# A graph layer on 8 cores: adjacency rows stored at multiples of 4096 bytes

**Profile.** How to read it: one execution, slowest core, us unless ns; L and a number is a source line. 1 busy time by engine, 2 the same in 40 slices (tenths; PEclk the granted TensorE clock), 3 DMA queues, 4 the chain that set the end, 5 groups by cost and what they waited for, 6 DMA issues and landing times.

```text
span 180.6 us, 2412 instructions; the slowest of 8 cores (178.6 to 180.6 us)
## 1 busy us (share of the span) xinstructions
PE 167.3 (93%) x896; PEld 140.9 (78%) x896; DVE 143.4 (79%) x147; ACT 110.9 (61%) x105; POOL 0.7 (0%) x6
## 2 busy tenths in 40 slices
PE   6659979999996899999899996999999999999994
PEld 5548858788885888887688885788888888888883
DVE  3258997789999779666779991998779899997692
ACT  3143848498668365635586865466566787776650
POOL 1000000000000000000000000000000000000000
PEclk9966999999999999999999999999999999999999
DMA  4999999999999999999999999999999999999922
GB/s 130 239 309 334 338 330 324 339 334 350 337 339 343 330 339 348 321 326 322 343 350 327 345 350 340 312 330 351 341 348 311 336 317 328 341 299 336 346 108 86
DMA packets 10459, 56.79 MB, mean 314 GB/s; under 512 B 1184, under 2 KB 1728, under 8 KB 6992
## 3 DMA queue, kind: packets, MB, share of 16 engines
q1 hardware_dynamic: 10448, 56.64, 94.0%
HBM read 56.00 MB, written 0.64 MB: 314 GB/s over the span
## 4 chain that ended last, share of the span: by engine, by line
DMA 48%; PE 37%; DVE 4%; SPq 4%; issue 3%; ACT 3%; DVEq 0%
DMA a_ring<-adj_blocks 36%; PE sums L480 33%; DMA item_ring<-item_groups 11%; PE h_ps L473 4%; DVE low_ring L392 3%; ACT high_ring L329 2%; SPq L296 2%; DVE h_low L384 1%; ACT user_t L361 1%; SPq L303 1%; SPq L302 0%; SPq L286 0%; SPq L299 0%; DVE xo L401 0%; SPq L298 0%
## 5 line engine op out<-in xcount | busy, mean ns | idle before, releaser
L392 DVE TENSOR_TENSOR low_ring<-a_ring,high_ring 128x1250 fp32r<-128x1250 f32 (+3 forms) x81 | 111.3, 1410 | 21.9 <-ACT high_ring L329 21.6
L329 ACT ACTIVATE high_ring<-a_ring 128x1250 fp32r<-128x1250 f32 (+3 forms) x81 | 94.8, 1206 | 53.8 <-DMA a_ring<-adj_blocks 53.7
L480 PE MATMUL sums<-high_ring,h_high 128*128 128x512 f32 (+1 forms) x234 | 60.6, 366 | 3.8 <-ACT high_ring L329 3.8
L480 PE MATMUL sums<-low_ring,h_high 128*128 128x512 f32 (+1 forms) x234 | 59.2, 361 | 2.1 <-DVE low_ring L392 2.0
L480 PE MATMUL sums<-high_ring,h_low 128*128 128x512 f32 (+1 forms) x234 | 59.3, 360 | 0.0
L480 PEld LDWEIGHTS sums<-high_ring,h_high 128*128 128x128 f32 x234 | 39.1, 193 | 11.0 <-issue 4.8
L480 PEld LDWEIGHTS sums<-low_ring,h_high 128*128 128x128 f32 x234 | 38.7, 192 | 11.0 <-DVE low_ring L392 4.2
L480 PEld LDWEIGHTS sums<-high_ring,h_low 128*128 128x128 f32 x234 | 39.0, 193 | 7.1
L473 PE MATMUL h_ps<-first,item_ring 128*128 128x128 f32 x144 | 18.2, 277 | 3.3 <-DMA item_ring<-item_groups 3.3
L473 PEld LDWEIGHTS h_ps<-first,item_ring 128*128 128x128 f32 x144 | 17.0, 192 | 4.3 <-issue 3.9
L377 DVE TENSOR_TENSOR h_sum<-h_ps,first 128x768 f32<-128x768 f32 x13 | 12.4, 954 | 8.1 <-PE h_ps L473 8.0
(11 more groups left out here) (31 smaller groups left out, 18.6 us busy)
## 6 DMA issues: line engine op xcount, KB each, us to landing
a_ring<-adj_blocks SPq DMA_DIRECT2D x27, 1250.0 KB, 21.2
a_ring<-adj_blocks SPq DMA_DIRECT2D x18, 625.0 KB, 9.4
item_ring<-item_groups SPq DMA_DIRECT2D x12, 384.0 KB, 20.8
a_ring<-adj_blocks SPq DMA_DIRECT2D x6, 512.0 KB, 7.8
xr<-x_rows SPq DMA_DIRECT2D x1, 640.0 KB, 11.6
first<-first_cols SPq DMA_DIRECT2D x1, 528.0 KB, 3.5
out<-xo SPq DMA_DIRECT2D x2, 256.0 KB, 2.2
a_ring<-adj_blocks SPq DMA_DIRECT2D x1, 339.0 KB, 7.0
```

Of the source, the lines that this page charges most:

```text
L329: nc.scalar.activation(ring(high_ring, HIGH_UNITS, i), raw(i), ACT.Copy).then_inc(high_done, 1)
L392: nc.vector.tensor_tensor(ring(low_ring, LOW_UNITS, i), raw(i), ring(high_ring, HIGH_UNITS, i).bitcast(F32), ALU.subtract).then_inc(low_do ...
L480: return nc.tensor.matmul(sums[b][:, 0:WIDTHS[b]], weights[:, at:at + HID], moving[:, lo:hi], start=start, stop=stop)
```

**Old kernel.**

| | before |
|---|---|
| time, median of 3 | 183.04 us |
| profiled execution, its own time | 182.39 us |
| its span, slowest core (all cores 178.6 to 180.6) | 180.6 us |
| TensorE matmul busy | 167.3 us (93%) |
| VectorE busy | 143.4 us (79%) |
| ScalarE busy | 110.9 us (61%) |
| bytes moved by DMA on this core | 56.79 MB |
| mean granted TensorE clock of this core | 0.981 |

**Task.**

```python
h = jnp.maximum(_layernorm(x, axis=-1), 0.0)
items = item_feat @ W_item.T + b_item
b = h @ W_user.T + b_user
out = x + relu(adj @ items + b)
```

**Modification.** The pitch of a row is rounded up to 1024 elements of 4 bytes, not to 64. The distance between rows goes from 5120 to 8192 bytes for a single tile and from 10240 to 12288 bytes for a pair. The pieces of the last 6 tiles change by their own widths (1024 columns keep 4096 bytes, 1536 columns go from 6144 to 8192). The useful bytes of every row, the number of transfers, their order, what each writes on the chip, and all instructions of the compute engines stay as they are. The gaps are not read.

```diff
 def pitch(cols):
-    return -(-cols // 64) * 64
+    return -(-cols // 1024) * 1024
```

**Outcome.** New time over old: 1.0385, so slower.

The kernel takes 190.25 us with the change (median of 4 runs, 189.38 to 190.53) against 182.89 us before: a ratio of 1.0385, 95% interval 1.0358 to 1.0413. It is slower by about 7 us. (The 183.04 us given ahead of the prediction are the median of three of the four runs before.) Runs in which the cores of one half of the chip had a clearly lower granted clock are left out of every time and ratio here: one of the single tiles alone at 8192 bytes and one of the pairs at 16384.

What follows compares the result with a forecast made beforehand. Saturated DMA engines (about 169.5 us of transfers) and TensorE (busy 167.3 us) were taken to bound the kernel together. No sum of terms is given for the 183.5 us forecast; the range was 180.5 to 192 us.

Steps and rivals of the forecast that it cites:

- the rate of the transfers decides, and nothing hides a lower one: Adjacency transfers on saturated DMA engines: 1% lower rate adds about 1.7 us to 169.5 us, 5% some 8 us.
- the end of the chain: Kernel's end: transfers in the chain up to 111 us, the last 20.38 us long, then 31.11 us of products without wait.
- the likeliest case: Adjacency reads from memory: addresses are mixed more thoroughly, so nothing changes; within 0.3% had chance 0.34.
- the other case: Adjacency reads: memory spreads load by address bits alone, some parts carry 23% over the mean; small allowance, slower 0.40.
- the rival: Pair rows: first 1808 bytes past multiples of 4096 read three times, against a mean of 2.44; small allowance, slower 0.40.
- fewer cuts at boundaries: Adjacency transfers: aligned starts raise the rate by 2%, remove TensorE's early waits, end at about 180.5 us; faster 0.26.

**Why the prediction was only partly right.**

**The slowdown's main cause.** The time went from 182.89 to 190.25 us because the rows of the 18 single tiles lie 8192 bytes apart. With these rows alone at 8192 bytes the kernel is 3.2% slower, against 3.85% for the whole change; at 8448 bytes, 256 more, it is 1.3% slower. In the whole change, single tiles at 12288 in place of 8192 bytes take the ratio from 1.0385 to 1.0163. So about 2 points, some 4 us, are the price of the distance of 8192 bytes itself. The packets of the traces bear this out. With single tiles alone moved, all packets of a core took 173.3 us per DMA engine at 8448 bytes and 176.5 at 8192, 3.2 us more (170.8 before). From the kernel before to the whole change, the mean 5000-byte packet, one row of a single tile, went from 249 to 281 ns, and the mean 10000-byte packet, one row of a pair, from 468 to 473 (all 8 cores). Over a core's packets that is 4.7 us per DMA engine for the rows of single tiles and 1.2 us for those of pairs. The rest of the slowdown, 1.1 to 1.7 points, is what layouts with gaps at other distances cost (12288 bytes, and 8448 or 12544), and it does not add up: pairs alone at 12288 bytes cost 1.7%, pairs and single tiles both at 12288 cost 1.6%.

**Right: the rate of the transfers decides, and nothing hides a lower one.** It was argued that 16 saturated DMA engines turn each per cent of rate into about 1.7 us, some 8 us for 5%. The fall of the mean rate of the slowest core from 314 to 301 GB/s cannot test that, since the bytes are the same and it is the longer span told again. Two other readings can. Core 5 lost 2396 kB against its own trace of before by 172 us, 7.1 us at 337 GB/s, and its span grew by 8.0. And the packets of a core took 6.2 us more per DMA engine (170.8 to 177.0), while the median time rose by 7.4 us. On core 5 a loss at the start was never made up, since the transfers were saturated before as well: its TensorE was 19 products behind at 28 us and 24 behind at 130 us.

**Only one core's view: the end of the chain.** The prediction read that the chain passes through transfers up to 111 us and ends on 31.11 us of products. That is core 0. In the same execution core 5, 0.1 us shorter, had transfers in its chain up to 167.8 us, and four more cores had them past 156 us. It did not mislead the forecast, as the transfers were taken to limit the kernel anyway.

**Wrong: the likeliest case.** The prediction took it as likeliest that addresses are mixed well enough for nothing to change, and put the time at 183.5 us. This step failed; the measured 190.25 us lies within the range of 180.5 to 192 us, near its upper end, which the allowance for the other case had kept open. Slower had the largest single chance, 0.40, but 0.60 was on no loss.

**Wrong: what was counted in the rival.** The loss was sought in pairs, whose rows read the first 1808 bytes past each multiple of 4096 more often than the rest. Yet with pairs at 12288 bytes core 5 still moved 337 GB/s between 40 and 130 us, against 339. The rows that matter most are those of the single tiles, which the text did not look at apart, and 4096 is not the distance that matters. Rows of 5000 bytes at 12288 bytes also start at multiples of 4096 and give 315 to 336 GB/s on the 8 cores between 20 and 28 us, where the change, with 8192 bytes, gives 242 to 286. A distance of 12288 puts every second row at 4096 past a multiple of 8192, a distance of 8192 puts all of them on one. Length is no full protection: pairs at 16384 bytes cost 4.2%. But their mean packet grew only from 468 to 481 ns, and all packets together by 2.8 us per engine, where the time grew by 7.7 us. The rest stands in DMA engines that had no packet under way: their share was 0.89 from 140 to 172 us on the slowest core, where 0.96 to 0.99 is what the cores of before had.

**Not what happened: fewer cuts at boundaries.** A gain from rows that start at such multiples, by fewer cuts at boundaries in memory, was the way to 180.5 us. No layout with gaps was faster than before. The fastest with every row of tiles and pairs on a multiple of 4096 bytes had a ratio of 1.0163, and the fastest with gaps at all 1.0112.

**What the Trainium skill says.** The Trainium skill, page "DMA: Bandwidth & Descriptors", section "Latency and other measured facts", reports DMA copies within HBM that slow down as the distance of their rows grows through large powers of two, 207 GB/s at 512 KiB and 103 at 4 MiB, puts this down to channels of the memory that the streams of the partitions hit together, marks that as an inference, and says that at 4 MiB 4 KiB more restored the rate while 192 bytes did not. The runs here load HBM into SBUF with rows much closer, and agree that such distances cost, at 8 KiB too, and that 4096 bytes more help. On small additions they came out the other way, at this distance: 256 bytes took the cost of the single tiles from 3.2% to 1.3%. The page "HBM Reference" of the Trainium skill, section "Specifications (TRN2)", gives about 716 GB/s for the memory that two cores share. The 8 cores each moved 335 to 338 GB/s between 40 and 130 us with the change, so two of them make 670 to 676 here, close to it.

**What stays open.** The collision itself is not seen in a trace. That rows which start at one place modulo 8192 meet in the same part of the memory is an inference from which distances cost. That the slow packets meet in something shared is a little better founded: with only the single tiles moved to 8192 bytes, the packets of the unmoved pairs that began before 32 us took 511 ns in the mean, against 471 before. With rows 8192 bytes apart, the rows that the 16 DMA engines read at one time lie at multiples of 8192 from one another, and whole transfers of 128 rows lie 1 MiB apart. Whether neighbouring rows, rows of different engines or rows of successive transfers meet was not told apart. Successive transfers have a part in it, since moving each by 20480 bytes, with rows still at 8192 and 12288, brought the ratio from 1.0385 to 1.0208. The same move on close rows cost nothing (0.9971).

For the 1.1 to 1.7 points that come with the other gaps there are two symptoms. The packets of a core take 2.0 to 2.6 us more per engine in these layouts, against the 2 to 3 us of time that they cost. And the 16 DMA engines drift apart, so that the last of them lands its share of a transfer about 8 us after the first at 130 to 145 us, against 5.0 us before; a transfer counts only when all have landed. Near the end the ring lets fewer tiles wait. That the fast engines then run dry fits the rate of 300 GB/s at a DMA share of 0.94 from 140 to 172 us on the slowest core with pairs alone at 12288 bytes, where the single tiles lie as before; it was not tested by itself. Why gaps lengthen packets and make the engines drift was not settled, and no run took the drift away while keeping the gaps.

**What to carry to other kernels.**

When the DMA engines are saturated, the distance between rows in memory is a parameter to measure: keep the rows of a transfer close, and do not round their distance up to 8192 or 16384 bytes. Where single tiles would have lain at 8192 bytes, 256 or 4096 bytes more took back over half of the loss. Look at the rate by stretches, not by its mean: 339 and 337 GB/s in the middle of the two traces showed at once that pairs were not where most of the time went. Compare a core with itself before and after: in one execution of the kernel before, the last transfer in the chain of core 0 ended at 111 us and that of core 5 at 167.8 us.

**What the runs showed of the hardware that was not expected.**

- A DMA share near 1.00 says little on the rate. Between 20 and 28 us core 5 stood at 0.96 with 242 GB/s, and at 1.02 with 343 before. An engine is as busy with a slow packet as with a fast one, and the slowest tenth of the 5000-byte packets went from over 412 to over 548 ns.
- The engines of one core need not keep pace. With pairs at 16384 bytes the first and last landing of a transfer lay 14.0 us apart (median, 100 to 130 us) while the slowest core still moved 327 GB/s between 40 and 130 us. The lowest rate comes after the pairs, at 275 GB/s and a DMA share of 0.89 from 140 to 172 us in that run.
- Two losses from the layout did not quite add up: 1.7% for pairs at 12288 bytes alone, 3.2% for single tiles at 8192 alone, 3.85% together.
